# 7x7 window attention: centring folded into the projection weights and into the residual, with one mean per strip

### Which function is being tuned?

```python
def layernorm(x, g, b, eps=1e-05):
    mu = x.mean(-1, keepdims=True)
    var = ((x - mu) ** 2).mean(-1, keepdims=True)
    return (x - mu) * jax.lax.rsqrt(var + eps) * g + b

def tblock(x, ...):
    net = mha(x, qkv_w, proj_w, proj_b, rel_table, rel_idx) + x   # 4 heads of 32
    net = layernorm(net, ln_g, ln_b)
    return (net @ fc1_w.T + fc1_b) @ fc2_w.T + fc2_b + net

def _forward(x, ...):            # x is (1, 128, 224, 224), float32
    net = tblock(window_partition(x, 7, 7), ...)      # 1024 windows of 49 tokens
    net = tblock(window_partition(net, 32, 32), ...)  # 49 windows of 1024 tokens
    return net

out = x + _forward(group_norm(x, 32), ...)
```

### What was edited?

The projection weights are centred over the output channels in setup, and the projection bias too (for both attention stages). In the block stage the residual is centred as well: one product per strip, in four column tiles of 32 columns of weights each, takes the mean of a strip over the channels; ScalarE copies it out; one transfer writes 4 rows of it to DRAM and a second one reads them back, spread over all 128 partitions; GpSimd subtracts it from the strip. The sum of projection and residual then has no mean, the centring product of each unit goes, and ScalarE squares the sum itself. The projection bias is added by VectorE together with the residual.

```diff
@@ -102,7 +102,7 @@
 
 TURN_STEPS = range(1, 32, 2)
 KT_RUN = 2
-BLOCK_TURNS = [("v", 0, UPS, 0), ("o", 0, -3, 1), ("cz", 0, -4, 2), ("t", 0, -2, 0), ("t", 1, -2, 3),
+BLOCK_TURNS = [("v", 0, UPS, 0), ("o", 0, -3, 1), ("t", 0, -2, 0), ("t", 1, -2, 3),
                ("k", 0, UPS, 1), ("var", 0, -4, 2), ("pj", 0, -3, 0), ("q", 0, UPS, 3), ("y", 0, -4, 2)]
 GRID_PER = {kind: 2 for kind in KINDS}
 BLOCK_PER = {kind: 2 if kind == "t" else 1 for kind in KINDS}
...
@@ -305,6 +306,7 @@
             for n, p in enumerate("bg"):
                 t.wait_ge(dve, 1 + 3 * n + 2)
                 t.matmul(ps[:, 2 + n, 0:P], center[:, :], gm_t[p][:, :], start=True, stop=True)
+                t.matmul(ps[:, 2 + n, P:P + 1], center[:, :], c["proj_b"][p][:, :], start=True, stop=True)
                 t.matmul(ps[:, 4 + n, 0:1], m_t[p][:, :], vecs[p][:, 1:2], start=True, stop=False)
                 for e in range(ET):
                     mm = t.matmul(ps[:, 4 + n, 0:1], fc2_t[p][:, e, :], vecs[p][:, 3 + e:4 + e],
...
@@ -368,6 +370,10 @@
                 v.wait_ge(pe, 2 + n + 1)
                 link(v.tensor_copy(c["mlp_t"][p][:, :], ps[:, 2 + n, 0:P]))
                 link(v.tensor_scalar(c["out_b"][p][:, :], ps[:, 4 + n, 0:1], vecs[p][:, 2:3], None, ALU.add))
+                link(v.tensor_copy(c["proj_b"][p][:, :], ps[:, 2 + n, P:P + 1]))
+                link(v.tensor_reduce(proj_sum[p][:, :], c["proj_t"][p][:, :], AX_X, ALU.add))
+                link(v.tensor_scalar(proj_sum[p][:, :], proj_sum[p][:, :], -1.0 / P, None, ALU.mult))
+                link(v.tensor_scalar(c["proj_t"][p][:, :], c["proj_t"][p][:, :], proj_sum[p][:, 0:1], None, ALU.add))
             assert at == D_STATS - 1
             take_stats(groups // 2, groups)
             v.wait_ge(chunk_used, NCHUNK)
...
@@ -389,7 +395,7 @@
 PIECE_ROWS = 15
 BIAS_PIECES = NH * GSPAN // PIECE_ROWS
 FLIPS_B = [PAD * par + BW * i for par in range(2) for i in range(BW)]
-D_STATS = 1 + 2 * 3 + 2 * 2 + 1
+D_STATS = 1 + 2 * 3 + 2 * 6 + 1
 D_GROUPVAR = D_STATS + 4
 
 
...
@@ -488,6 +496,18 @@
                     load(s + 2)
                 for i in range(UPS):
                     half = i // 2
+                    if there(s + 1, NSTRIP) and i == 2:
+
+                        sp.wait_ge(taken["mn"], s + 2)
+                        if positive(s + 1):
+                            sp.wait_ge(mean_in, 16 * (s + 1))
+                        sp.dma_start(strip_row[0, :].rearrange("(a t) -> a t", a=P // SQUARE),
+                                     mean_s[0:P:SQUARE, :]).then_inc(mean_out, 16)
+                        sp.wait_ge(mean_out, 16 * (s + 2))
+                        if positive(s):
+                            sp.wait_ge(taken["pj"], s * UPS)
+                        sp.dma_start(res[:, 1 - p, :], bass.AP(strip_row.tensor, 0, [[0, P], [1, STRIP]])
+                                     ).then_inc(mean_in, 16)
                     if there(s + 1, NSTRIP) and i % 2:
 
 
...
@@ -566,11 +586,15 @@
                                               probs_t[:, 1 - b, (n // 2) * 2 + a, PAD * (n % 2):PAD * (n % 2) + BT],
                                               start=True, stop=True)
                         mm.then_inc(made["o"], 1)
-                    if there(u - 4, NU):
-                        t.wait_ge(taken["pj"], u - 3)
-                        enter("cz", u)
-                        t.matmul(m_ps[:, bank["cz"], 0:UT], c["center"][:, :], z[:, b, :],
-                                 start=True, stop=True).then_inc(made["cz"], 1)
+                    if i == 0 and there(s + 1, NSTRIP):
+                        enter("var", u)
+                        if positive(s + 1):
+                            t.wait_ge(taken["mn"], s + 1)
+                        for a in range(P // SQUARE):
+                            mm = t.matmul(m_ps[SQUARE * a:SQUARE * (a + 1), bank["var"], 0:UT],
+                                          c["mean_w"][:, 0:SQUARE], xn[:, 1 - p, a * UT:(a + 1) * UT],
+                                          start=True, stop=True)
+                        mm.then_inc(made["mn"], 1)
                     if there(u - 2, NU):
 
                         t.wait_ge(probs_made, u - 1)
...
@@ -588,7 +612,9 @@
                         t.matmul(m_ps[:, bank["k"], 0:UT], qkv_t[:, P:2 * P], xn[:, 1 - p, i * UT:(i + 1) * UT],
                                  start=True, stop=True).then_inc(made["k"], 1)
                     if there(u - 4, NU):
-                        t.wait_ge(taken["cz"], u - 3)
+                        t.wait_ge(sq_made, u - 3)
+                        if i == 0 and there(s + 1, NSTRIP):
+                            t.wait_ge(taken["mn"], s + 2)
                         enter("var", u)
                         t.matmul(m_ps[:, bank["var"], 0:UT], c["mean_w"][:, :], sq[:, :],
                                  start=True, stop=True).then_inc(made["var"], 1)
...
@@ -634,11 +660,16 @@
                         if positive(u - 4):
                             a.wait_ge(made["pj"], u - 4)
                         a.activation(att[:, 1 - b, :], m_ps[:, bank["o"], 0:UT], ACT.Copy).then_inc(taken["o"], 1)
+                    if i == 0 and there(s + 1, NSTRIP):
+                        a.wait_ge(made["mn"], s + 2)
+                        if positive(s + 1):
+                            a.wait_ge(mean_out, 16 * (s + 1))
+                        a.activation(mean_s[:, :], m_ps[:, bank["var"], 0:UT], ACT.Copy).then_inc(taken["mn"], 1)
                     if there(u - 4, NU):
-                        a.wait_ge(made["cz"], u - 3)
+                        a.wait_ge(taken["pj"], u - 3)
                         if positive(u - 4):
                             a.wait_ge(made["var"], u - 4)
-                        a.activation(sq[:, :], m_ps[:, bank["cz"], 0:UT], ACT.Square).then_inc(taken["cz"], 1)
+                        a.activation(sq[:, :], z[:, b, :], ACT.Square).then_inc(sq_made, 1)
                     if there(u - 2, NU):
                         for k in range(2):
                             a.wait_ge(made["t"], (u - 2) * 2 + k + 1)
...
@@ -722,8 +753,10 @@
                         pr = p if i >= 3 else 1 - p
                         if i >= 3:
                             v.wait_ge(res_made, s + 1)
-                        v.tensor_tensor(z[:, 1 - b, :], m_ps[:, bank["pj"], 0:UT],
-                                        res[:, pr, q * UT:(q + 1) * UT], ALU.add).then_inc(taken["pj"], 1)
+                        v.nop(nofuse=True)
+                        v.scalar_tensor_tensor(z[:, 1 - b, :], m_ps[:, bank["pj"], 0:UT], c["proj_b"]["b"][:, 0:1],
+                                               res[:, pr, q * UT:(q + 1) * UT], ALU.add, ALU.add
+                                               ).then_inc(taken["pj"], 1)
                     if i == 2 and there(s + 2, NSTRIP):
                         norm_strip(s + 2, p)
                     if there(u - 4, NU):
...
@@ -760,14 +793,9 @@
                             g.wait_ge(exp_done, u)
                         g.tensor_tensor(shifted[:, :, :], score[:, b, :, :], spread(row_max[:, b, :], 2, BT),
                                         ALU.subtract).then_inc(shift_done, 1)
-                    if i == 3 and there(s + 1, NSTRIP):
-
-                        g.wait_ge(normed, s + 2)
-                        if positive(s):
-                            g.wait_ge(taken["pj"], s * UPS)
-                        g.nop(nofuse=True)
-                        g.tensor_scalar(res[:, 1 - p, :], xn[:, 1 - p, 0:STRIP], c["proj_b"]["b"][:, 0:1], None,
-                                        ALU.add).then_inc(res_made, 1)
+                    if i == 0 and there(s, NSTRIP):
+                        g.wait_ge(mean_in, 16 * (s + 1))
+                        g.tensor_tensor(res[:, p, :], xn[:, p, 0:STRIP], res[:, p, :], ALU.subtract).then_inc(res_made, 1)
                     if there(u - 4, NU):
 
                         if i == 0 and positive(s - 2):
```

More of the change, by code:

```diff
@@ L91, in spread @@
     return bass.AP(ap.tensor, ap.offset, dims)
-KINDS = ("w", "var", "y", "k", "q", "r", "pj", "cz", "v", "o", "t")
+KINDS = ("w", "mn", "var", "y", "k", "q", "r", "pj", "cz", "v", "o", "t")
 GRID_TURNS = [("w", 0, 1, 0), ("var", 0, -1, 0), ("w", 1, 1, 0), ("y", 0, -1, 0), ("k", 0, 1, 0),
@@ L128, in tenant_before, with build @@
             return None
-def build(nc, x, w, out, net1, net2, inverses):
+def build(nc, x, w, out, net1, net2, inverses, strip_row):
     x_flat = x.rearrange("a c h w -> (a c) (h w)")
@@ L159, in build @@
         with ExitStack() as own:
-            block_stage(nc, own, x_flat, net_flat, kept)
+            block_stage(nc, own, x_flat, net_flat, strip_row, kept)
         with ExitStack() as own:
@@ L180, in setup_stage @@
     small = sb("small", [P, 8])
+    proj_sum = {p: sb(f"proj_sum_{p}", [P, 1]) for p in "bg"}
     gbias_in = sb("gbias_in", [GW, NH, GREL, GW])
@@ L407, with block_stage @@
 RESTACK = 16 * NH * 4
```

(9 more changed lines are left out.)

### Where does the old version spend its time?

The page is one execution under the profiler, slowest core; times in us unless marked ns, Lnnn a source line. Parts: engine busy times, 40 slices in busy tenths (PEclk is TensorE's granted clock), DMA queues, the critical chain, the costliest instruction groups (busy, mean ns, idle before and its releaser), DMA issues. The chain is left out here.

```text
span 4994.7 us, 120428 instructions
## 1 busy us (share of the span) xinstructions
PE 4698.4 (94%) x45990; PEld 3092.4 (62%) x45990; DVE 4049.3 (81%) x6550; ACT 4013.5 (80%) x6874; POOL 1214.2 (24%) x870
## 2 busy tenths in 40 slices
PE   2899999997999999999999999999999999999953
PEld 1677777764666666666666666666666666666633
DVE  5788888884888888888888888888888888888833
ACT  0677777775888888888888888888888888888844
POOL 0455555551111111211211121121111112112100
PEclk9999999997999999999999999999999999999976
DMA  6566666652112112112211211221121121122168
GB/s 230 137 160 165 164 162 159 158 139 57 44 52 56 47 48 58 51 48 53 58 45 51 56 50 47 57 58 44 53 56 46 50 56 53 47 55 58 33 264 362
DMA packets 282594, 448.09 MB, mean 90 GB/s; under 512 B 77616, under 2 KB 195888, under 8 KB 279344
## 3 DMA queue, kind: packets, MB, share of 16 engines
q1 hardware_dynamic: 264624, 386.39, 28.2%
q10 hardware_dynamic: 16400, 28.38, 1.5%
q0 software_dynamic: 1008, 25.69, 1.2%
HBM read 156.83 MB, written 77.87 MB: 47 GB/s over the span
## 5 line engine op out<-in xcount | busy, mean ns | idle before, releaser
L1127 DVE CUSTOM_DVE_ANT_0 g_score<-g_s_ps,gbias 128x1024 f32<-128x1024 f32 x1568 | 1917.7, 1223 | 560.7 <-PE g_s_ps L991 546.3
L1083 ACT ACTIVATE g_probs<-g_score,row_min 128x1024 f32<-128x1024 f32 x1568 | 1801.3, 1149 | 338.7 <-DVE row_min L1127 320.5
L975 PEld LDWEIGHTS g_t_ps<-ident,g_probs 128*128 128x128 f32 x12544 | 1452.0, 141 | 367.6 <-issue 84.6
L975 PE MATMUL g_t_ps<-ident,g_probs 128*128 128x128 f32 x12544 | 1644.6, 274 | 5.4 <-DVE g_probs_t L1137 2.7
L1137 DVE COPY g_probs_t<-g_t_ps 128x512 f32<-128x512 f32 x1568 | 1075.4, 686 | 2.8 <-PE g_t_ps L975 2.8
L1074 ACT ACTIVATE g_probs_t<-g_t_ps 128x512 f32<-128x512 f32 x1568 | 931.4, 594 | 110.4 <-PE g_t_ps L975 104.7
L991 PE MATMUL g_s_ps<-g_kstack,g_qstack 128*128 128x512 f16 x3136 | 942.5, 382 | 13.3 <-DMA g_qstack<-g_ql 13.3
L1018 PE MATMUL g_o_ps<-g_probs_t,g_vals 128*32 128x256 f32 x12544 | 839.2, 385 | 1.0 <-DVE g_probs_t L1137 0.9
L991 PEld LDWEIGHTS g_s_ps<-g_kstack,g_qstack 128*128 128x128 f16 x3136 | 243.3, 98 | 666.9 <-issue 371.7
L1183 POOL TENSOR_SCALAR fin<-g_y,out_b_g 128x512 f32<-128x512 f32 x98 | 153.4, 1565 | 1955.0 <-issue 1651.9
L1018 PEld LDWEIGHTS g_o_ps<-g_probs_t,g_vals 128*32 128x32 f32 x12544 | 327.7, 109 | 268.5 <-issue 132.7
(11 more groups left out here) (138 smaller groups left out, 5804.0 us busy)
## 6 DMA issues: line engine op xcount, KB each, us to landing
stack<-parts SPq DMA_DIRECT2D x1024, 98.0 KB
chunk<-in_x SPq DMA_DIRECT2D x49, 512.0 KB, 8.3
strip<-in_x SPq DMA_DIRECT2D x32, 784.0 KB, 7.3
net<-done_strip SPq DMA_DIRECT2D x32, 784.0 KB, 4.4
tokens<-net SPq DMA_DIRECT2D x49, 512.0 KB, 4.1
g_kstack<-g_kh SPq DMA_DIRECT2D x392, 64.0 KB, 2.0
g_kstack<-g_kl SPq DMA_DIRECT2D x392, 64.0 KB, 2.0
g_qstack<-g_qh SPq DMA_DIRECT2D x392, 64.0 KB, 2.0
```

The lines of the kernel that those rows point to most:

```text
L975: mm = t.transpose(t_ps[:, k, m * P:(m + 1) * P], probs[:, b, at:at + P], c["ident"][:, :])
L1083: a.activation(probs[:, b, :], score[:, b, :], ACT.Exp, bias=row_min[:, b:b + 1], scale=-1.0, accum_out=row_sum[:, p, s:s + 1]).then_inc(e ...
L1127: v_.tensor_tensor_reduce(score[:, b, :], s_ps[:, b, :], c["gbias"][:, h, at:at + GW, :].rearrange("p r c -> p (r c)"), 1.0, 3.0e38, ALU.a ...
```

### How long did it take before?

| what | value |
|---|---|
| median of three runs | 4994.71 us (4993.55 to 4996.59) |
| profiled execution, its own time | 4997.02 us |
| its span in the profile | 4994.7 us, granted clock 0.979 |
| TensorE busy in the whole span | 4698.4 us (94%) |
| VectorE, ScalarE, GpSimd busy in the whole span | 4049.3, 4013.5, 1214.2 us |
| stretch 300 to 600 us: TensorE, VectorE, ScalarE, GpSimd busy | 298.78, 263.05, 231.18, 171.82 us |
| the same stretch: granted clock, DMA share, GB/s | 1.00, 0.63, 161 |
| GpSimd shift by the row maximum (128x784), line 761 | 1517 ns each |
| residual add (128x392) on VectorE, line 725 | 562 ns each |

### What did the forecast say?

TensorE (27.8 us per strip) and the DMA issue queue (27.6 to 29.6) were to bound it: 28.7 us per strip, 1.4 less, 45 us over 32 strips, setup 1 to 2 us more; 4952 us, range 4922 to 4990.

### Did it help?

Run time stayed within half a per cent, down by 0.18%.

The changed kernel takes 4985.59 us (median of 14 runs, 4979.76 to 4991.88) against 4994.67 us before on the same chip: 9 us less, a ratio of 0.9982 with a 95% interval of 0.9974 to 0.9989. The forecast was 4952 us (4922 to 4990): 45 us less in the block stage and 1 to 2 us more in setup.

What follows compares the result with a forecast made beforehand.

Steps and rivals of the forecast that it cites:

- What TensorE sheds counts until something else binds: Strip stage: TensorE, busy 298.8 of 300 us, is nearly never idle, so its removed work shortens the strip until another limit.
- 2.3 us per strip: TensorE's net saving in the strip stage: 3.1 us of centring products less 0.8 us of mean product, leaving 27.8 us.
- the second limit: DMA issue queue: 24.4 us of work per strip, with two new transfers and the wait between them 27.6 to 29.6 us.
- The small transfer's round trip: Issue queue stands still until the small transfer has landed: 2.0 us, behind a queue up to 4 us.
- The spread copy of 0.8 MB: Read-back of the mean over the partitions: 5 to 7 us to landing, delaying the stack transfers and the residual.
- 0.8 us for the product: Mean product on TensorE, once per strip: four column tiles of 392 columns in two passes, an estimated 0.8 us.
- GpSimd's subtraction: GpSimd's residual, 4.96 us before: the subtraction, twice the size of the 1.52 us shift, should take 3 us.
- VectorE's 26.5 us per strip: VectorE in the strip stage: stays at 26.5 us, as the add with two operands replaces one of the same size.
- already end just as their scores begin: Stack transfers in the strip stage: they have no slack before their scores, so the spread copy delays them.
- Setup's extra small operations: Setup, ahead of the block stage: the added small operations cost 1 to 2 us.

### Why was the prediction wrong?

The prediction had the direction right and the size wrong: 9 us came off in place of 43. It gave a gain of less than 0.2% a chance of 0.10, and that is what was measured (0.18%). That 4985.6 us still lies inside the range of 4922 to 4990 us is luck as far as the mechanism goes: what the prediction named as a reason for a smaller gain was an issue queue that needs up to 29.6 us per strip, and it needed some 26.5.

**The main cause.** The removed centring product had filled a gap in which TensorE would otherwise have waited. (A unit is 8 windows, a strip four units; the times are from the profiles.) The transposes that follow write into the PSUM bank of the value products, and ScalarE's two copies out of it end 2.37 us after those products start. With centring, the transposes started 2.75 us after the values; without it, 2.51 us. So of the 0.77 us taken out of each unit 0.24 us came off there, and the whole unit went from 7.54 to 7.34 us. TensorE, busy 298.8 of 300 us before, is busy 283.0 after. The Trainium skill, "PSUM — Partial Sum Buffer", section "PSUM bank collisions raise a hardware error", says that accesses of different engines to one bank are not arbitrated and have to be kept apart by semaphores. By that rule, the wait of the transposes cannot simply be dropped; the trace shows the wait, 0.47 us of the products in 60 of some 80 units, and no run leaves it out.

That this wait held the unit was tried in two ways. With the banks dealt out otherwise, so that the transposes do not write into the bank of the values, units of 6.97 us appeared, but the MLP product waited for VectorE instead and the kernel took 4989.7 us. With the variance product moved into the gap, the plain units took 6.96 us, with the mean path and without.

**The second cause.** Twice per strip the scores need newly stacked queries and keys, and mostly it is the first unit of a strip that has to wait for them. They come by 16 transfers that start after the second unit of the strip before, and they take some 13.5 us from the first issue to the first score: in the kernel after from 591.83 to 605.37 (start us, duration us).

```profile
591.83 11.80 SPq L522 DMA_DIRECT2D stack<-parts  x16
603.72 0.55 SPq L504 DMA_DIRECT2D strip_row<-mean_s  x1
605.42 0.32 SPq L509 DMA_DIRECT2D res<-strip_row  x1
607.17 11.16 SPq L522 DMA_DIRECT2D stack<-parts  x16
```

The first issue comes 1.18 us after the scores of the unit in which it falls (590.65), so 14.7 us have to fit into two units. Two of 7.54 us (15.08) hid that nearly always; two of 7.34 us (14.68) just about, and two of 6.96 us (13.92) do not. In 600 us the weight loads of the scores waited 19.4 us for stacks after the change, in 27 waits, and 13.6 us in 19 waits before. With half of these transfers left out the changed kernel took 4970.7 us in place of 4985.6, with strips of 29.67 us throughout. With the gap ahead of the transposes also filled (the variance product moved into it) and no mean path (neither the mean product nor its copy and transfers), the kernel took 4914.2 us, while filling it with all stack transfers in place gave only 4964.8. Without the mean path and with neither edit it took 4972.9.

**Point by point.**

- "What TensorE sheds counts until something else binds" was the step that failed. The prediction took 2.3 us per strip off the time that TensorE needs, as if each centring product's 0.77 us were free to go; 0.20 us per unit went. A busy share of 99.6% did not say that the work was back to back by need: a wait lay hidden beneath the product that was removed. The timeline before already had it (L631 is ScalarE's second copy of the values, L572 the centring product, L581 the transposes):

```profile
607.71 0.59 ACT L631 ACTIVATE vals<-m_ps 64x512 f32<-64x512 f32 x1
607.90 0.93 PE L572 MATMUL m_ps<-z,center 128*128 128x392 f32 x2
608.41 1.05 PEld L581 LDWEIGHTS m_ps<-ident,probs 128*128 128x128 f32 x8 [0.21 <-issue]
608.67 1.04 PE L581 MATMUL m_ps<-ident,probs 128*128 128x128 f32 x8
```

  The copy ended at 608.30, the weight load of the transposes began at 608.41 and they themselves at 608.67, so at most some 0.26 us could come off there.
- The prediction saw the second limit in SyncE's issue queue, which was to need 27.6 to 29.6 us per strip and so to be nearly full. That was wrong. After the change the queue still waits 46.8 us of 300: it works 25.5 us per strip and stands 1.1 us for the small transfer. It is on the second path all the same, as a delay and not by being full: 11.8 of the 13.5 us from first issue to first score go by while it issues the 16 transfers. The small transfer's round trip was about right: issued at 603.72, its successor issued at 605.42, 1.70 us. The Trainium skill, "DMA: Bandwidth & Descriptors", section "Anatomy of one DMA — SWDGE (gpsimd) path", gives about 2.0 us as the fixed cost of a transfer on GpSimd's path; the trace, on SyncE's queue, lies a little below.
- The spread copy of 0.8 MB was to delay stacks and residual. It landed in 5.1 us (5 to 7 forecast), but it delays them hardly at all in the running strips: without both transfers, and with the mean product kept, they are 30.13 against 30.17 us. The delay shows once, at the start of the stage, where the first attention copy of ScalarE comes 4.5 us later with the transfers than without. The kernel without them took 4981.0 us against 4985.6; the ratios to the kernel before (0.9977 and 0.9982) do not tell the two apart.
- The mean product itself lengthened its unit from 7.34 to 7.64 us, 0.30 us per strip. Without product, copy and transfers the kernel took 4972.9 us, 10 to 13 us less. The forecast had 0.8 us for the product; the trace has it at 0.9 us, but it lies in the gap and so costs less than its own length. The groups by line of the kernel after, 500 to 800 us (count, busy us, mean ns, idle us before):

```profile
L798 POOL TENSOR_TENSOR res<-xn,res 128x1568 f32<-128x1568 f32 x10 | 37.5, 3751 | 4.0 <-DMA res<-strip_row 4.0
...
L757 DVE SCALAR_TENSOR_TENSOR z<-m_ps,proj_b_b,res 128x392 f32<-128x392 f32 x39 | 24.3, 623 | 8.5 <-PE m_ps L624 8.4
...
L594 PE MATMUL m_ps<-xn,mean_w 128*32 128x392 f32 x80 | 8.7, 506 | 0.0
```

- GpSimd's subtraction takes 3.75 us (3 forecast, 4.96 before), and VectorE's add with two operands takes 623 ns where the plain add took 562 ns. VectorE's 26.5 us per strip stayed, and it was not the limit: with the gap filled and half of the stacks it is busy 281 us of 300.
- That the stack transfers "already end just as their scores begin" was right, and it is the second cause. It was charged to the new transfers, though; what it did was to keep part of any saving, from whatever source.
- Setup's extra small operations were to cost 1 to 2 us. The first product of the block stage starts at 132.46 us, 0.28 us sooner than before, so the profiles show no cost.

The sum for the strip (300 to 900 us): 4 x 7.34 + 0.30 = 29.66 us by the wait for the value copies and the mean product, 29.67 us as measured with half of the stack transfers, and 0.50 us that went with the other half of them, 30.17 us. Of the 0.50 us, the trace puts 0.17 us down to score products that wait for a stack and 0.13 us to value products that wait for VectorE's sum; the rest it does not name. Before it was 4 x 7.54 + 0.19 = 30.35 us. Of the 3.1 us per strip that the centring products took, 0.8 came off; the mean product gave 0.3 and what the stacks hold up another 0.3 of that back. For the whole program, the profiles have 10.1 us off over the unit steps of the stage, 2.4 us off behind the last one and 4.1 us more ahead of the first, 8.4 us in all.

What stays open: whether the issuing of the 16 transfers (0.6 to 0.75 us each) or the moving of their data makes the 13.5 us, as leaving half of them out removes both; the changed kernel whole with both limits taken away was not run.

### What carries over to other kernels?

Before counting the removal of an operation from a busy engine as a gain, ask what the next operation on that engine waits for, and when that was ready: as long as that moment does not move, the gain is at most the distance between it and the operation's old start. Here that was 0.37 us (0.26 us from the start of its weight load), readable in the timeline before, and 0.24 us of the 0.77 came off. And where two chains of nearly equal length close a loop, as a unit's wait for a bank to be emptied and a strip's stack transfers here, both must be shortened for either to pay in full: in the kernel without the mean path one alone gave 8 or 13 us, both together 59 us.

### What was not expected of the hardware?

Four column tiles of 32 columns ran side by side in the mean product: eight instructions of 392 columns, 506 ns each in the mean, kept TensorE busy 8.7 us in ten strips, 0.87 us a strip, against 0.93 us for the one full-width centring product of two passes. And spreading 6.1 KB from DRAM to 784 KB over 128 partitions landed in 5.1 us, near the 4.4 us of the strip's plain store of the same size.
